# Token attention: dividing each row tile's outputs by the softmax sums instead of P, with the P^T copies on two engines

**Profiler page.** One profiled execution on the slowest core, in us unless ns is written; L12 is line 12 of the kernel. 1 busy time (PEld: TensorE's weight loads), 2 busy tenths in 40 slices (PEclk: granted clock), 3 DMA queues, 4 the chain that ended last, 5 costly groups with the idle time before them and its releaser, 6 DMA issues. The chain is left out here.

```text
span 502.2 us, 7435 instructions; the slowest of 8 cores (491.5 to 502.2 us)
## 1 busy us (share of the span) xinstructions
PE 402.9 (80%) x2480; PEld 336.0 (67%) x2480; DVE 316.5 (63%) x780; ACT 245.7 (49%) x575; POOL 157.7 (31%) x100
## 2 busy tenths in 40 slices
PE   0799999756486788778549999567799968989995
PEld 0688888645374575656438788356688757979994
DVE  2555556644968489889372786589878625862243
ACT  2377675315455376677213344476655532653330
POOL 1266662011322132212100341077500000667860
PEclk9999999987587697798859999679899997899999
DMA  7910000029300000000060000293000008764001
GB/s 194 295 35 3 0 1 1 0 72 298 135 1 1 0 1 3 0 1 1 1 189 0 1 0 1 70 306 110 1 2 0 2 0 247 257 213 133 34 0 42
DMA packets 25061, 33.30 MB, mean 66 GB/s; under 512 B 4672, under 2 KB 15168, under 8 KB 24896
## 3 DMA queue, kind: packets, MB, share of 16 engines
q1 hardware_dynamic: 25024, 32.83, 21.0%
HBM read 32.30 MB, written 0.52 MB: 65 GB/s over the span
## 5 line engine op out<-in xcount | busy, mean ns | idle before, releaser
L844 POOL TENSOR_TENSOR bw_W_l<-bw_W_in,bw_W_h 128x1024 fp32r<-128x1024 f32 x12 | 28.5, 2376 | 76.5 <-DVE bw_W_h L840 76.5
L657 ACT ACTIVATE at_Pr<-at_Pr,at_least 128x128 f32<-128x128 f32 (+3 forms) x64 | 36.2, 566 | 29.7 <-DVE at_least L724 29.6
L717 DVE TENSOR_SCALAR at_Pr<-at_Pr,at_rden 128x128 f32<-128x128 f32 (+3 forms) x64 | 43.9, 686 | 0.0
L724 DVE CUSTOM_DVE_ANT_0 at_Pr<-at_S_bank,all_mask 128x128 f32<-128x128 f32 (+3 forms) x64 | 30.7, 480 | 18.6 <-PE at_S_bank L580 18.2
L1435 POOL TENSOR_TENSOR ew_Wd_l<-ew_Wd_in,ew_Wd_h 128x1024 fp32r<-128x1024 f32 x8 | 19.8, 2481 | 70.0 <-ACT ew_Wd_h L1425 70.0
L586 PE MATMUL at_T_bank<-all_ident,at_Pr 128*128 128x128 f32 x160 | 34.0, 317 | 7.3 <-DVE at_Pr L717 5.6
L1430 POOL TENSOR_TENSOR ew_W_l<-ew_W_in,ew_W_h 128x2048 fp32r<-128x2048 f32 x7 | 32.3, 4616 | 15.2 <-ACT ew_W_h L1420 15.2
L165 POOL TENSOR_TENSOR tok_E_l<-all_H,tok_E_h 128x512 fp32r<-128x512 f32 x16 | 21.3, 1333 | 45.4 <-ACT tok_E_h L325 24.6
L652 ACT COPY at_PT<-at_T_bank 128x128 f32<-128x128 f32 (+3 forms) x64 | 26.9, 422 | 16.2 <-PE at_T_bank L586 16.2
L1304 ACT ACTIVATE ba_Pr<-ba_Pr,ba_least 128x256 f32<-128x256 f32 (+1 forms) x32 | 19.7, 617 | 27.2 <-DVE ba_least L1340 27.1
L586 PEld LDWEIGHTS at_T_bank<-all_ident,at_Pr 128*128 128x128 f32 x160 | 22.1, 158 | 13.6 <-DVE at_Pr L717 11.1
(11 more groups left out here) (264 smaller groups left out, 1366.9 us busy)
## 6 DMA issues: line engine op xcount, KB each, us to landing
bw_W_in<-in_blk_w SPq DMA_DIRECT2D x6, 1024.0 KB, 15.7
bw_W_in<-in_blk_wo SPq DMA_DIRECT2D x8, 512.0 KB, 8.8
ew_W_in<-in_wg SPq DMA_DIRECT2D x8, 512.0 KB, 7.0
ew_W_in<-in_wu SPq DMA_DIRECT2D x8, 512.0 KB, 8.0
ew_Wd_in<-in_wd SPq DMA_DIRECT2D x8, 512.0 KB, 8.8
tok_W_in<-in_tok_w SPq DMA_DIRECT2D x1, 1536.0 KB, 13.5
aw_W_in<-in_attn_w SPq DMA_DIRECT2D x1, 1280.0 KB, 17.4
bp_norm<-in_blk_norm SPq DMA_DIRECT2D x1, 1280.0 KB, 7.3
```

Of the source, the lines that this page charges most:

```text
L657: act.activation(Pr[s % NP][:, 0:n], Pr[s % NP][:, 0:n], ACT.Exp, bias=least[:, one], scale=-1.0, accum_out=den[:, one])\
L717: dve.tensor_scalar(Pr[w % NP][:, 0:n], Pr[w % NP][:, 0:n], rden[:, one], None, ALU.mult).then_inc(p_norm, 1)
L724: dve.tensor_tensor_reduce(out=Pr[s % NP][:, 0:n], in0=S_bank[s % 2][:, 0:n], in1=mask[:, SEQ - n:SEQ], scale=-SCALE, scalar=-MASKED, op0= ...
L844: pool.tensor_tensor(self.piece(self.W_l, i), self.piece(self.W_in, i), self.piece(self.W_h, i).bitcast(F32), ALU.subtract).then_inc(self. ...
```

**Timings so far.**

- time, median of 3 runs: 503.43 us (503.27 to 504.17)
- profiled execution, slowest core: 502.2 us (cores 491.5 to 502.2)
- busy over the whole span: PE 80%, DVE 63%, ACT 49%, POOL 31%
- first and last score matmul of the stage (L580): 118.7 and 235.0 us
- the split of a row tile's outputs, 128x512 out of PSUM: ACT copy L663 0.59 us, then DVE subtract L734 0.69 us

**Task.**

```python
q = apply_rope((x @ wq.T + bq).reshape(b, l, 16, 32))
k = apply_rope((x @ wk.T + bk).reshape(b, l, 2, 32))
v = (x @ wv.T + bv).reshape(b, l, 2, 32)
scores = einsum('bhgqd,bhkd->bhgqk', q, k) * scale      # causal, 512 x 512 for each head
attn = softmax(scores, axis=-1)
out = einsum('bhgqk,bhkd->bhgqd', attn, v)              # -> (b, l, 512)
return out @ wo.T
```

**Change tried.** P stays unnormalised: its reciprocal and its multiply leave VectorE's slots. The row sums of a tile's 16 heads are collected ([128, 16]); once in a row tile VectorE inverts them all, GpSimd spreads each over its head's 32 channels, TensorE turns that in four transposes, ScalarE copies it to SBUF, and VectorE multiplies the tile's transposed outputs by it on their way out of PSUM. The split of the outputs then reads that product, with its subtract on GpSimd instead of VectorE. P^T of odd units is copied by VectorE, of even units by ScalarE. P is turned 3 slots after its scores instead of 4, the product with V comes 5 slots after instead of 6, and there are 4 buffers of P instead of 5.

```diff
-    TURN, APPLY = 4, 6
-    NP = 5
+    TURN, APPLY = 3, 5
+    NP = 4
-    SPLIT, OUT = 1, 3
+    INVERT, SPREAD, SPLIT, OUT = -APPLY + 1, -1, 1, 3
...
+        wide, spread = rs[:, 0:D], m.sb("spread", [P, D])
+        O_n = spread
...
@@ gpsimd
                 pool.wait_ge(roped, j)
+                pool.wait_ge(r_done, max(j - 1, 0))
...
+                if (j := tile_at(s, INVERT)) is not None:
+                    pool.wait_ge(rden_ok, j + 1)
+                    pool.wait_ge(roped, min(j + 2, QT))
+                    pool.tensor_copy(wide.rearrange("p (h c) -> p h c", c=DH), rden[:, j % 2].unsqueeze(2).to_broadcast([P, HQ, DH])).then_inc(widened, 1)
+                if (j := tile_at(s, SPLIT)) is not None:
+                    pool.wait_ge(o_norm, j + 1)
+                    pool.wait_ge(o_hi, j + 1)
+                    pool.tensor_tensor(O_l[:].rearrange("p g n -> p (g n)"), O_n[:], O_h[:].rearrange("p g n -> p (g n)").bitcast(F32),
+                                       ALU.subtract).then_inc(o_lo, 1)
...
@@ tensor
             def turn(w):
-                pe.wait_ge(p_norm, w + 1)
-                pe.wait_ge(pt_ok, max(w - 1, 0))
+                pe.wait_ge(p_done, w + 1)
+                pe.wait_ge(pt_odd if w % 2 else pt_even, w // 2)
...
-                pe.wait_ge(o_lo, j)
+                pe.wait_ge(o_norm, j)
...
+            def spread_out(j):
+                pe.wait_ge(widened, j + 1)
+                free(x_uses, ("spread", j))
+                for g in range(GROUPS):
+                    mm = pe.transpose(X_bank[:, bass.ts(g, P)], wide[:, bass.ts(g, P)], ident[:])
+                mm.then_inc(r_done, 1)
...
@@ scalar
-                if 0 <= s - TURN < U:
+                if 0 <= s - TURN < U and (s - TURN) % 2 == 0:
...
+                    act.copy(turned_to(w), turned_from(w)).then_inc(pt_even, 1)
...
+                if (j := tile_at(s, SPREAD)) is not None:
+                    act.wait_ge(r_done, j + 1)
+                    act.wait_ge(o_lo, j)
+                    act.copy(spread[:], X_bank[:]).then_inc(r_out, 1)
                 if (j := tile_at(s, SPLIT)) is not None:
-                    act.wait_ge(pv_done, (j + 1) * GROUPS)
+                    act.wait_ge(o_norm, j + 1)
...
-                    act.copy(O_h[:].rearrange("p g n -> p (g n)"), O_bank[:]).then_inc(o_hi, 1)
+                    act.copy(O_h[:].rearrange("p g n -> p (g n)"), O_n[:]).then_inc(o_hi, 1)
...
@@ vector
-            def invert(w):
-                one = slice(w % NP, w % NP + 1)
-                dve.wait_ge(p_done, w + 1)
-                dve.reciprocal(rden[:, one], den[:, one]).then_inc(rden_ok, 1)
-
-            def normalise(w):
-                n, one = width(w), slice(w % NP, w % NP + 1)
-                dve.wait_ge(rden_ok, w + 1)
-                dve.tensor_scalar(Pr[w % NP][:, 0:n], Pr[w % NP][:, 0:n], rden[:, one], None, ALU.mult).then_inc(p_norm, 1)
...
-                if 0 <= s - 2 < U:
-                    normalise(s - 2)
-                if 0 <= s - 1 < U:
-                    invert(s - 1)
+                if 0 <= s - TURN < U and (s - TURN) % 2:
+                    w = s - TURN
+                    dve.wait_ge(pt_done, w + 1)
+                    dve.wait_ge(pv_done, max(w // SIDE - 1, 0))
+                    dve.tensor_copy(turned_to(w), turned_from(w)).then_inc(pt_odd, 1)
+                if (j := tile_at(s, INVERT)) is not None:
+                    dve.wait_ge(p_done, (j + 1) * HQ)
+                    dve.wait_ge(widened, max(j - 1, 0))
+                    dve.reciprocal(rden[:, j % 2], den[:, j % 2]).then_inc(rden_ok, 1)
...
                 if (j := tile_at(s, SPLIT)) is not None:
-                    dve.wait_ge(o_hi, j + 1)
-                    dve.tensor_tensor(O_l[:].rearrange("p g n -> p (g n)"), O_bank[:], O_h[:].rearrange("p g n -> p (g n)").bitcast(F32),
-                                      ALU.subtract).then_inc(o_lo, 1)
+                    dve.wait_ge(pv_done, (j + 1) * GROUPS)
+                    dve.wait_ge(r_out, j + 1)
+                    dve.wait_ge(o_lo, j)
+                    dve.tensor_tensor(O_n[:], O_bank[:], spread[:], ALU.mult).then_inc(o_norm, 1)
```

More of the change, by code:

```diff
@@ L459, in attention_stage @@
         O_h, O_l = XT_h, XT_l
-        least, den, rden = m.sb("least", [P, NP]), m.sb("den", [P, NP]), m.sb("rden", [P, NP])
+        least, den, rden = m.sb("least", [P, NP]), m.sb("den", [P, 2, HQ]), m.sb("rden", [P, 2, HQ])
+        wide, spread = rs[:, 0:D], m.sb("spread", [P, D])
+        O_n = spread
         mv = moments.mv
@@ L474, in attention_stage @@
         st_done, st_out = m.sem("st_done"), m.sem("st_out")
-        s_done, s_masked, p_done, rden_ok, p_norm = m.sem("s_done"), m.sem("s_masked"), m.sem("p_done"), m.sem("rden_ok"), m.sem("p_norm")
-        pt_done, pt_ok, pv_done = m.sem("pt_done"), m.sem("pt_ok"), m.sem("pv_done")
+        s_done, s_masked, p_done, rden_ok = m.sem("s_done"), m.sem("s_masked"), m.sem("p_done"), m.sem("rden_ok")
+        pt_done, pt_even, pt_odd, pv_done = m.sem("pt_done"), m.sem("pt_even"), m.sem("pt_odd"), m.sem("pv_done")
+        widened, r_done, r_out, o_norm = m.sem("widened"), m.sem("r_done"), m.sem("r_out"), m.sem("o_norm")
         o_hi, o_lo, wo_done, added = m.sem("o_hi"), m.sem("o_lo"), m.sem("wo_done"), m.sem("added")
@@ L481, in width, with turned_to, turned_from @@
             return P * (w // HQ + 1)
+        def turned_to(w):
+            return PT[w // SIDE % 2][:, 0:w // HQ + 1, w % SIDE]
+        def turned_from(w):
+            return T_bank[w % 2][:, 0:width(w)].rearrange("p (k n) -> p k n", n=P)
         def group_at(s):
@@ L509, in attention_stage, with output_uses @@
         x_uses, y_uses = [], [("kv", 0)]
-        slots(lambda s: y_uses.append(("out", j)) if (j := tile_at(s, OUT)) is not None else None,
+        def output_uses(s):
+            if (j := tile_at(s, SPREAD)) is not None:
+                x_uses.append(("spread", j))
+            if (j := tile_at(s, OUT)) is not None:
+                y_uses.append(("out", j))
+        slots(output_uses,
               lambda j, step, i: x_uses.append((step, j, i)) if step in ("turn", "stack") else y_uses.append(("kv", j)) if (step, i) == ("project", 0) else None)
@@ L548, in free @@
                     what, j, *i = uses[n - 1]
-                    pe.wait_ge(*{"turn": (x_lo, j), "stack": (st_out, STACKS * j + sum(i) + 1), "kv": (biased, 3 * j + 3), "out": (added, j + 1)}[what])
+                    pe.wait_ge(*{"turn": (x_lo, j), "stack": (st_out, STACKS * j + sum(i) + 1), "kv": (biased, 3 * j + 3), "spread": (r_out, j + 1), "out": (added, j + 1)}[what])
             def project(j, step, i):
@@ L590, in apply @@
                 j, g = divmod(f, GROUPS)
-                pe.wait_ge(pt_ok, (f + 1) * SIDE)
-                pe.wait_ge(o_lo, j)
+                pe.wait_ge(pt_even, (f + 1) * SIDE // 2)
+                pe.wait_ge(pt_odd, (f + 1) * SIDE // 2)
+                pe.wait_ge(o_norm, j)
                 for k in range(j + 1):
@@ L614, in slot @@
                     apply(f)
+                if (j := tile_at(s, SPREAD)) is not None:
+                    spread_out(j)
                 for g in range(GROUPS):
@@ L645, in slot @@
             def slot(s):
-                if 0 <= s - TURN < U:
+                if 0 <= s - TURN < U and (s - TURN) % 2 == 0:
                     w = s - TURN
-                    j, h = divmod(w, HQ)
-                    f = w // SIDE
                     act.wait_ge(pt_done, w + 1)
-                    act.wait_ge(pv_done, max(f - 1, 0))
-                    act.copy(PT[f % 2][:, 0:j + 1, h % SIDE], T_bank[w % 2][:, 0:P * (j + 1)].rearrange("p (k n) -> p k n", n=P)).then_inc(pt_ok, 1)
+                    act.wait_ge(pv_done, max(w // SIDE - 1, 0))
+                    act.copy(turned_to(w), turned_from(w)).then_inc(pt_even, 1)
                 if s < U:
+                    j, h = divmod(s, HQ)
                     n, one = width(s), slice(s % NP, s % NP + 1)
                     act.wait_ge(s_masked, s + 1)
-                    act.wait_ge(rden_ok, max(s - NP + 1, 0))
-                    act.activation(Pr[s % NP][:, 0:n], Pr[s % NP][:, 0:n], ACT.Exp, bias=least[:, one], scale=-1.0, accum_out=den[:, one])\
+                    act.wait_ge(rden_ok, max(j - 1, 0))
+                    act.activation(Pr[s % NP][:, 0:n], Pr[s % NP][:, 0:n], ACT.Exp, bias=least[:, one], scale=-1.0, accum_out=den[:, j % 2, h:h + 1])\
                        .then_inc(p_done, 1)
+                if (j := tile_at(s, SPREAD)) is not None:
+                    act.wait_ge(r_done, j + 1)
+                    act.wait_ge(o_lo, j)
+                    act.copy(spread[:], X_bank[:]).then_inc(r_out, 1)
                 if (j := tile_at(s, SPLIT)) is not None:
-                    act.wait_ge(pv_done, (j + 1) * GROUPS)
+                    act.wait_ge(o_norm, j + 1)
                     act.wait_ge(proj_done, min(j + 3, QT))
```

(2 more changed lines are left out.)

**Effect.** Run time went down by 2.9%.

| | before | after |
|---|---|---|
| time, median | 503.35 us | 489.51 us |
| ratio, 95% interval | | 0.9712 (0.9687 to 0.9737) |
| span of the slowest core | 502.2 us | 487.2 us |
| the stage's stretch, 8 cores: median (range) | 129.2 us (127.1 to 130.8) | 116.4 us (116.3 to 117.1) |

Both medians are of four executions; one execution after the change (522.36 us) and one of a run further down (544.54 us) had the cores of one die at a lower granted clock, about 0.77 and 0.76, and the ratio, the spans and all readings of traces leave them out.

A forecast was written before the change was run, and what follows sets the result against it. VectorE was taken to set the pace in the later row tiles, with TensorE the limit once it is relieved. Gains of 14 us less 1 to 2 us at the end, net about 12.5, gave 491 us, range 483 to 499.

The forecast's parts named there:

- one sum of what leaves VectorE, about 40 us: VectorE over the stage: loses multiplies, 43.9 us with stalls, and reciprocals, 9.6; gains P^T copies, 13.5; net about 40 us less.
- TensorE stood behind the multiply: Later row tiles: beside GpSimd's 2.36 us subtract the multiply takes 2.25 us, not 0.41; TensorE and ScalarE wait behind it.
- TensorE's 27.84 us becomes the limit: In the 35 us stretch of later tiles, VectorE falls to about 21 us, so TensorE's busy 27.84 us limits the gain.
- The shares of the tiles: Gain of about 5 us in the 35 us stretch, 3 in the 30 us one, 3 each in first and last tile.
- The price of the added chain: End of the last tile: longer by 1 to 2 us; the chain spreading the sums otherwise runs beside later slots.
- its adverse case: TensorE's lower clock sets slots; tiles wait for sums' chain and GpSimd, about 2.4 us in four tiles: 506 us; slower 0.08.
- The copies: VectorE takes 32 P^T copies, 13.5 us at ScalarE's mean of 0.42 us, which ScalarE loses.

**Why the prediction was right, and where its steps were wrong.**

**The time.** 491 us was forecast, in a range of 483 to 499; 489.5 us was measured. The direction holds, and so does the place: what the change takes off VectorE in the stage is what counted. With nothing done but leaving out the reciprocals and the multiply of P, the kernel before falls to 489.3 us, as far as with the whole change. That the size hit so closely is in part luck, as the steps below show.

**The main cause is the standing still, not the work.** The prediction saw a multiply of 0.41 us take 2.25 us beside a GpSimd subtract, called it a part of VectorE's load, and went on with one sum of what leaves VectorE, about 40 us, stalls and work alike. The runs show that over the stage the stall is worth more than the whole gain. With GpSimd's 12 weight subtracts held back until the stage was over, the kernel with the multiply ran the stage in 111.6 us instead of 129.2, and its multiplies took 25.3 us instead of 43.9. Under the same condition the changed kernel took 114.1 us instead of 116.4. So the change gives 12.8 us with the subtracts beside it and costs 2.5 us without them. The 25.3 us of multiply and 10.0 us of reciprocals that are left without a stall are not quite free: the kernel without them took 0.7 us less in the third tile and 1.4 us less in the fourth, even with the subtracts in place. What they cost in all is not shown, as no run left out both the division and the subtracts.

That TensorE stood behind the multiply, as the prediction said, is to be seen in the page before, in its transposes of P (part 5), and so is that it hardly does with the subtracts held back (second line, page of that run):

```profile
L586 PE MATMUL at_T_bank<-all_ident,at_Pr 128*128 128x128 f32 x160 | 34.0, 317 | 7.3 <-DVE at_Pr L717 5.6
...
L585 PE MATMUL at_T_bank<-all_ident,at_Pr 128*128 128x128 f32 x160 | 30.6, 293 | 2.3 <-DVE at_Pr L716 1.1
```

In the trace of the kernel before, the stall reads like this (timeline, start us and us, tile 2):

```profile
144.56 2.36 POOL L844 TENSOR_TENSOR bw_W_l<-bw_W_in,bw_W_h 128x1024 fp32r<-128x1024 f32 x1 [6.58 <-DVE bw_W_h L840]
...
144.74 2.27 DVE L717 TENSOR_SCALAR at_Pr<-at_Pr,at_rden 128x128 f32<-128x128 f32 x1
```

The multiply of 128 columns, 0.28 us in other slots, ends 0.09 us after the subtract, whose beginning it missed by 0.18 us. In VectorE's order it stands one mask behind the cast that starts the subtract, so it was caught nearly each time: on the slowest core ten of the 64 multiplies took over 1 us, for 12 subtracts. The changed kernel has in that place mostly masks and copies that read PSUM, and a copy of 256 columns took 0.42 us inside a subtract as well as beside none. The Trainium skill, page "SBUF — State Buffer", section "SBUF: two separate sides", says that one pair of SBUF ports is shared by VectorE and GpSimd as an exclusive lock: a GpSimd operation, or a VectorE operation that works through two ports or has two inputs in SBUF, holds it for its whole length, and the other one waits. For the multiply the trace agrees, by the 0.09 us between the two ends; through how many ports it works no row shows.

**"TensorE's 27.84 us becomes the limit" was wrong.** The prediction took TensorE's busy time in a stretch as a floor. That busy time was long because the granted clock was 0.80 there: in the third tile TensorE's busy time fell from 24.35 to 20.18 us, for about the same instructions, with the clock at 1.00. Nor was it a limit afterwards: TensorE was busy for 20.18 of the tile's 27.30 us. The clock is a part of the loss. With VectorE's work untouched and TensorE only kept at matmuls during its waits, the granted clock in the second and third tile rose to 0.95 and 0.94 from 0.77 and 0.86 (medians of the cores), the stage fell from 129.2 to 125.8 us, and the time to 497.4 us, 5.8 us less than before. From these figures I estimate that a higher clock alone is worth between a quarter of the gain (3.4 of 12.8 us of the stage) and two fifths (5.8 of 13.8 us of the time). The causes do not add up one by one: in the second tile the higher clock alone gave 2.4 us, leaving out the division alone gave 2.0 us at a clock of 0.78, and the whole change, at 0.94, gave 7.1 us. The stalls do not account for the whole loss of clock either: without them the second tile stood at 0.88, but with the division left out and the subtracts in place it stood at 0.78, where TensorE's longest waits, 1.0 to 1.6 us, were for splits, centring and the outputs' add of the tile before. What keeps the clock higher there in the changed kernel is not shown.

**The shares of the tiles were wrong.** Forecast were 3, 3, 5 and 3 us for the four tiles; measured were 2.3, 7.1, 2.6 and 1.3 (the stretches that it went by are nearly the tiles). The second tile was under-sized; its clock rose most (0.77, after the change 0.94), and 5.1 of its 7.1 us do not come with the missing division alone. The third and fourth were over-sized: the missing division alone gave 4.4 and 4.7 us there, and the changed kernel pays a part of it back. The sum came out near because the errors offset each other, which is luck.

**The price of the added chain was under-sized.** Forecast were 1 to 2 us, at the end of the last tile alone. Against the kernel before without any division, the changed kernel is 1.8, 3.4 and 2.4 us longer in the third tile, the fourth and the end. The output split, whose subtract now runs on GpSimd, was priced once and is paid in each tile: TensorE waits 2.07, 2.40, 1.91 and 2.87 us for its low part, against 1.20, 1.20, 1.19 and 1.43 before. At the end the timeline after the change shows where (start us, us; in brackets the idle time before, and what ended it):

```profile
222.47 2.36 POOL L882 TENSOR_TENSOR bw_W_l<-bw_W_in,bw_W_h 128x1024 fp32r<-128x1024 f32 x1 [4.05 <-DVE bw_W_h L878]
...
222.91 0.25 DVE L766 RECIPROCAL at_rden<-at_den 128x16 f32<-128x16 f32 x1
...
224.77 0.61 POOL L560 COPY at_rs<-at_rden 128x512 f32<-128x512 f32 x1
225.44 0.66 PE L632 MATMUL at_X_bank<-all_ident,at_rs 128*128 128x128 f32 x4 [1.45 <-POOL at_rs L560]
...
227.18 0.69 DVE L773 TENSOR_TENSOR at_spread<-at_O_bank,at_spread 128x512 f32<-128x512 f32 x1 [2.45 <-PE at_O_bank L624]
227.90 0.62 ACT L703 CAST at_XT_h<-at_spread 128x512 fp32r<-128x512 f32 x1 [1.18 <-DVE at_spread L773]
...
228.66 1.26 POOL L564 TENSOR_TENSOR at_XT_l<-at_spread,at_XT_h 128x512 fp32r<-128x512 f32 x1 [3.27 <-ACT at_XT_h L703]
229.97 0.50 PE L70 MATMUL ft_Y_bank<-aw_Wo_h,at_XT_l 128*128 128x512 f32 x1 [2.87 <-POOL at_XT_l L564]
```

The sums are inverted by 223.2 us, but GpSimd is in a weight subtract until 224.8, so TensorE waits 1.45 us; and its wait for the split's low part is 2.87 us, with a GpSimd subtract of 1.26 us as the last link. The prediction had named a GpSimd busy with a weight piece only in its adverse case; it happens, and the gain covers it. What makes the fourth tile 3.4 us longer is not settled: TensorE waits 1.05 us there for the copy of the spread sums and 0.7 us more than before for the split, but the shorter offsets and the fewer buffers of P were not tried apart from the chain.

**The copies.** Giving half of the P^T copies to VectorE was counted as 13.5 us moved, neither gain nor loss; they took 15.6 us there. With all of them back on ScalarE the changed kernel took 489.9 us: it is neither.

**What to carry to other kernels.**

When an operation's mean time does not follow its width, look for what runs beside it before counting its work: here 18.6 of the multiply's 43.9 us were time in which VectorE stood behind a GpSimd operation, and moving that operation freed 17.6 us of the stage with the multiply kept. A busy time of TensorE at a lowered clock is not a floor: here 24.35 us of it became 20.18. A change that relieves an engine should be tried against a change that only moves what it collides with. Here that move gave the stage more than the change did, but not the kernel: with the subtracts behind the stage it took 510.8 us in all, as the next stage began only after them. A place for them where they collide with nothing and are still in time was not tried.

**What was not expected of the hardware.**

The multiply by a scalar is not the only VectorE operation that stands still beside GpSimd; two that read two SBUF tiles do so too. After the change the stacking subtract rose from 1.21 to 2.06 us in the mean, and with the weight subtracts moved behind the stage it is back at 1.22. The rotary add rose from 0.76 to 1.23 us and stays there with them moved: what it meets is the change's own subtract of the outputs on GpSimd, beside which it took 1.70 us in the second and the third tile. Moving the weight subtracts shortens the changed kernel's stage by 2.3 us, from 116.4 to 114.1 us. Of this 1.2 us fall at the end, where GpSimd's spread of the sums no longer stands behind a subtract, so VectorE's stalls beside the weight subtracts are worth about 1 us there.

Matmuls in TensorE's waits whose results are overwritten made a kernel faster, 503.2 to 497.4 us, with the granted clock in the second tile up from 0.77 to 0.95, although the first tile grew by 0.7 us (25.4 to 26.1).
